# Flamingo block on one core: scores over 32 rows in pairs, one Q copy, narrow V, layer norms on GpSimd

## The chip, the cores and the metric

The kernel runs on one NeuronCore of a Trainium2 chip, as one program. The time is the device time of one execution, in microseconds. A core has five engines that run side by side, each with its own instruction stream in order: TensorE (matrix products), VectorE and ScalarE (elementwise work, both can read PSUM), GpSimd (elementwise work in SBUF, and transfers with computed addresses) and SyncE (transfers). They wait for each other through semaphores.

## The reference

Two layers over x of 64 sequences x 64 tokens x 128 channels (4096 tokens), each of them cross attention and then an expert layer, all in float32 and each added to x with a gate:

```python
x = x + tanh(g_xattn[0]) * L0_xattn(layernorm(x), ctx, ctx)   # 16 heads of 8, softmax over 64 keys
x = x + tanh(g_ffn[0])   * L0_ffn(layernorm(x))               # 2 of 8 experts, hidden 256
x = x + tanh(g_xattn[1]) * L1_xattn(layernorm(x), ctx)        # one head, similarity of 64 x 64
x = x + tanh(g_ffn[1])   * L1_ffn(layernorm(x))               # 2 of 8 experts, rank 64
```

The change touches the first line and the layer norm of the second. In the first, with H = 16 and DH = 8:

```python
wq = (q @ wq_w.T + wq_b).reshape(b, t, H, DH)    # the same for wk, wv
scores = einsum('bthd,bshd->bhts', wq, wk) / sqrt(DH)
attn = einsum('bhts,bshd->bthd', softmax(scores), wv)
out = attn.reshape(b, t, d) @ wo_w.T + wo_b
```

## The kernel before

The 4096 tokens are 32 chunks of 128. Stage A (attention, then the gate of the first expert layer) takes two chunks at a time: 16 units `u`. Stage B runs 80 blocks of 128 sorted tokens through the experts, stage C is the second attention and stage D the second expert layer (8 units of four chunks each).

In stage A one unit goes through these steps. `norm` (line 774, VectorE) subtracts the mean from the tokens and multiplies with the reciprocal root that GpSimd made (`rstd`, lines 428 to 431), one instruction per chunk, into `xn`. `a_xt` transposes them, `a_qk` (lines 1432, 1433) makes the projections Q and K in bank 4, 128 channels x 256 tokens each. `a_qks` on ScalarE copies them out. The 16 heads are four groups `g` of four: rows 32g to 32g+31 of the projections belong to group g. Q is copied in four pieces, one per group, each of them 32 rows into a tile of its own (`QT[.., g, ..]`) whose other rows hold zeros. K is copied four times over all rows (`Kb[.., j, ..]`), each copy with a mask that keeps the rows of head j of every group. So a product over 128 rows of group g's Q tile with the four K copies gives four heads' scores next to each other, 256 columns (64 keys x 4).

`a_s` (line 1442) makes the scores of one group: four products, for two sequences (`b`, the upper and the lower 64 rows of the bank) in each of two chunks (`p`), into bank g % 2. In float32 each product is recorded as two passes, so a group is 8 records. VectorE takes the maximum over each row's 64 keys (`a_max`, line 796) and subtracts it (`a_sub`, line 800) into `Pr`; ScalarE takes the exponential (`a_exp`, line 550); TensorE transposes (`a_pt`), ScalarE copies out (`a_pts`, line 556, into `PT`), and `a_pv` (line 1460) multiplies with V. V is laid out as 18 columns per pair of heads (`Vb`): for a pair of heads the keys of the even one are in rows 0 to 63 and of the odd one in rows 64 to 127, so even heads are kept in the upper half and odd heads in the lower half of 16 columns, and two more columns of ones give the sums. To get that, `a_v` (line 1425) multiplies the context with `wv_eo`, two copies of the V weights with the other heads' columns at zero, and `a_vs` (line 788) copies 512 columns from bank 5. `a_rec` and `a_nrm` divide, `a_at` and `a_y` (lines 1472, 1474) transpose and project, `a_x` (line 817) adds to `xs`.

Then the unit is gated. `sums` and `moments` (lines 756, 763) make the statistics on VectorE, GpSimd's `rstd(1, u, 2)` the reciprocal root, `r_ln` (VectorE, through line 774) the normed tokens `xr`. `r_x` and `r_lg` (TensorE) transpose them and make the logits, VectorE finds the two best experts (`largest`; `experts`, whose first instruction is `dif`, line 840), marks them (`chosen`, line 882), TensorE counts ranks (`r_rank`, lines 1496 to 1500), VectorE makes row numbers (`r_pos`, `r_own` with `ohp` and `run`, `r_keep` with `rowu`, line 905), and GpSimd sends the rows of `xr` to `sent` with four indirect transfers (`send`, line 443). GpSimd also takes a power for the second weight (`second_weight`, line 436), and in each of the first eight units it makes the low part of one expert's weights (`w12_low`, line 463, 512 columns; the high part is made by ScalarE, line 571).

The order is written out by hand. On each engine `it_a(u, s)` lists what it does in one turn, mixing the steps of units u-3 to u+3, and `pipelined` runs it for the units. In a turn TensorE does the transposes 0 and 1 of unit u and its V, then the scores of unit u+1, group by group, with the transposes, projections and gating products of other units between them, then the products with V, Q and K of unit u+2, and last the ranks of unit u-2. The scores of group 0 wait for `a_qks`, those of group g for the subtraction of group g-2 (the bank must be free). ScalarE ends its turn with the four exponentials of unit u+1 and then the Q and K copies of unit u+2. VectorE goes through maxima and subtractions 0 to 3 of unit u+1 with small gating work between them; between subtraction 2 and maximum 3 stand `a_x`, the logits' copy, `sums` and `largest`, and between maximum 3 and subtraction 3 stand `experts` and `moments`. GpSimd's turn is `rstd(1, u+1)`, `second_weight(u)`, `send(u)`, `w12_low(u)`; after unit 9 it also writes eight blocks of zeros (`zero_after(0)`, line 478).

## Time and profile before

| | |
|---|---|
| median of 3 runs | 590.03 us (589.79 to 590.3) |
| the profiled execution | 585.72 us, span 584.0 us, mean granted clock 0.974 |
| TensorE busy | 497.6 us (85%), 4438 instructions |
| TensorE weight loads | 400.6 us (69%) |
| VectorE busy | 415.6 us (71%), 1690 instructions |
| ScalarE busy | 317.2 us (54%), 775 instructions |
| GpSimd busy | 231.2 us (40%), 328 instructions |

Times in the rows are counted from the start of the span. PE is TensorE, PEld its weight loads, DVE VectorE, ACT ScalarE, POOL GpSimd. An engine's busy time overlaps the others'; what sets the time is the chain of waits between them. PEclk is the granted TensorE clock as a share of full speed (1.00 is 2.4 GHz, 0.50 is 1.2 GHz).

### The profile page before, as it was taken

Reading aid. Unit: us, or ns where it says so; the run is one execution under the profiler, and the core shown is the slowest. Engines: PE = TensorE matmul, PEld = TensorE weight load, DVE = VectorE, ACT = ScalarE, POOL = GpSimd, SP = SyncE. Lnnn points to the kernel's source line nnn. Section 1 sums busy time; section 2 is a strip of 40 time slices with the busy share of each in tenths; the row PEclk is TensorE's granted clock in tenths of the full one; section 3 lists DMA queues with packets and bytes.
Section 4 is the critical chain, followed back from the end, with each engine's and each line's share of the span. In section 5 each row is a group of like instructions: output and inputs, shape, how many; then the busy total and the mean of one; then the engine's idle time right before and its main releaser. Section 6 shows DMA issues by size and latency. Waiting matters only on the chain.

```text
span 584.0 us, 14989 instructions
## 1 busy us (share of the span) xinstructions
PE 497.6 (85%) x4438; PEld 400.6 (69%) x4439; DVE 415.6 (71%) x1690; ACT 317.2 (54%) x775; POOL 231.2 (40%) x328
## 2 busy tenths in 40 slices
PE   0479988888888888988999999896987898799997
PEld 0246666666666666766788877774875688699997
DVE  4766688878788867766775557773586665688874
ACT  1357666666666675535555555555453343355553
POOL 2610144444444355455500173745647531422230
PEclk9989999999999999979999999999899899799999
DMA  9502000000000011013452343431312210000111
GB/s 254 224 10 66 27 29 29 27 27 27 27 27 27 29 56 56 21 49 92 128 155 82 89 133 94 114 86 46 112 44 76 63 36 2 2 20 18 36 38 37
DMA packets 48120, 36.72 MB, mean 63 GB/s; under 512 B 6466, under 2 KB 43970, under 8 KB 47812
## 3 DMA queue, kind: packets, MB, share of 16 engines
q1 hardware_dynamic: 31332, 21.13, 11.9%
q0 software_dynamic: 4640, 9.45, 5.4%
q10 hardware_dynamic: 12096, 5.51, 3.3%
q8 instruction: 24, 0.39, 0.3%
q14 instruction: 28, 0.23, 0.1%
HBM read 22.44 MB, written 13.63 MB: 62 GB/s over the span
## 4 chain that ended last, share of the span: by engine, by line
PE 53%; DVE 15%; issue 12%; ACT 10%; POOL 7%; DMA 1%; POOLq 1%; DVEq 0%; ACTq 0%
PE bank L1412 12%; PE bank L1442 7%; PE bank L1602 6%; PE bank L1768 5%; ACT Kb L544 4%; PE bank L1588 4%; DVE Pr L800 3%; ACT QT L542 3%; PE bank L1706 3%; PE bank L1589 3%; PE bank L1590 3%; POOL yg L454 3%; DVE mx L796 2%; DVE dif L840 2%; PE bank L1755 2%
## 5 line engine op out<-in xcount | busy, mean ns | idle before, releaser
L443 POOL DMA_INDIRECT sent<-xr,rowu x64 | 62.7, 980 | 95.5 <-DVE rowu L905 80.8
L1442 PE MATMUL bank<-Kb,QT 128*64 128x256 f32 x512 | 72.4, 405 | 27.7 <-ACT Kb L544 25.0
L454 POOL DMA_INDIRECT yg<-done,gidx x64 | 62.8, 981 | 24.1 <-issue 17.9
L1442 PEld LDWEIGHTS bank<-Kb,QT 128*64 128x64 f32 x512 | 32.2, 140 | 49.2 <-issue 20.1
L796 DVE TENSOR_REDUCE mx<-bank 128x8 f32<-128x512 f32 x64 | 44.1, 688 | 29.6 <-PE bank L1442 29.3
L1099 DVE TENSOR_TENSOR act<-sil,bank 128x256 f32<-128x256 f32 x80 | 33.6, 420 | 32.9 <-ACT sil L603 32.0
L550 ACT ACTIVATE Pr<-Pr 128x512 f32<-128x512 f32 x64 | 36.8, 623 | 35.9 <-DVE Pr L800 35.9
L428 POOL TENSOR_TENSOR ve<-mv,half 128x4 f32<-128x4 f32 (+1 forms) x40 | 9.0, 224 | 116.3 <-DVE mv L763 116.0
L603 ACT ACTIVATE sil<-bank 128x256 f32<-128x256 f32 x80 | 30.7, 383 | 42.8 <-PE bank L1590 42.8
L1602 PE MATMUL bank<-f0w_s,aT 128*128 x320 | 49.6, 278 | 0.9 <-DVE yb L1105 0.6
L556 ACT ACTIVATE PT<-bank 128x512 f32<-128x512 f32 x64 | 36.5, 603 | 20.9 <-PE bank L1412 20.2
L800 DVE TENSOR_TENSOR Pr<-bank,mx 128x512 f32<-128x512 f32 x64 | 43.6, 681 | 0.5
L1602 PEld LDWEIGHTS bank<-f0w_s,aT 128*128 128x128 f32 x320 | 41.9, 191 | 1.7 <-issue 1.3
L1588 PE MATMUL bank<-f0w_h,xbh 128*128 x80 | 39.4, 492 | 3.6 <-DVE xbl L1094 2.0
L774 DVE TENSOR_SCALAR xn<-xs,ln 128x128 f32<-128x128 f32 (+1 forms) x96 | 33.3, 402 | 7.9 <-POOL ln L431 6.6
L1460 PEld LDWEIGHTS bank<-Vb,PT 128*64 128x64 f32 x1024 | 33.6, 138 | 6.8 <-issue 4.6
L1412 PE MATMUL bank<-cst,Pr 128*128 128x128 f32 x256 | 37.1, 279 | 1.1 <-issue 1.0
L431 POOL TENSOR_TENSOR ln<-ve,half 128x4 f32<-128x4 f32 (+3 forms) x40 | 36.4, 909 | 0.0
L1412 PE MATMUL bank<-cst,xn 128*128 128x128 f32 x96 | 17.7, 297 | 20.9 <-DVE xn L774 20.5
L1460 PE MATMUL bank<-Vb,PT 128*64 128x18 f32 x1024 | 34.5, 211 | 0.0
L690 ACT ACTIVATE hg<-bank 128x512 f32<-128x512 f32 x32 | 19.2, 599 | 27.8 <-PE bank L1757 27.7
L598 ACT ACTIVATE xbh<-bank 128x128 fp32r<-128x128 f32 x80 | 22.2, 277 | 21.6 <-PE bank L1412 15.2
(220 smaller groups left out, 1341.9 us busy)
## 6 DMA issues: line engine op xcount, KB each, us to landing
xb<-sent SPq DMA_DIRECT2D x80, 64.0 KB
done<-yb ACTq DMA_DIRECT2D x80, 64.0 KB
xs<-x_dram SPq DMA_DIRECT2D x4, 512.0 KB, 6.8
cT<-ctx_t_dram SPq DMA_DIRECT2D x16, 128.0 KB, 2.1
f0w_s<-f_w_dram SPq DMA_DIRECT2D x1, 2048.0 KB, 10.3
cT<-ctx_t_dram SPq DMA_DIRECT2D x8, 256.0 KB, 2.9
ctk<-ctx_tok_dram SPq DMA_DIRECT2D x8, 256.0 KB, 3.4
out_dram<-xs SPq DMA_DIRECT2D x8, 256.0 KB, 2.3
```

What stands on the lines that cost most here:

```text
L431: nc.gpsimd.tensor_tensor(ln[:, bass.ds(u * n, n), 1], ve[:, h, 0:n], half[:, 2:3].to_broadcast([P, n]), ALU.pow).then_inc(S(f"ln{k}"), 1)
L443: nc.gpsimd.indirect_dma_start(sent, bass.IndirectOffsetOnAxis(ap=rowu[:, s, 2 * k + c:2 * k + c + 1], axis=0), xr[:, s, c, :], None).then ...
L454: nc.gpsimd.indirect_dma_start(yg[:, s, j, :], None, done[u // (U4 // HALVES)], bass.IndirectOffsetOnAxis(ap=gidx[:, s, j:j + 1], axis=0)) ...
L550: nc.scalar.activation(Pr[:, s, g, :], Pr[:, s, g, :], ACT.Exp).then_inc(S("a_exp"), 1)
L556: nc.scalar.activation(PT[:, g, :], bank[6 + g % 2][:], ACT.Copy).then_inc(S("a_pts"), 1)
L796: nc.vector.tensor_reduce(mx[:, g, :], scores(g), AX, ALU.max).then_inc(S("a_max"), 1)
L800: nc.vector.tensor_tensor(Pr[:, s, g, :].rearrange("p (m k) -> p m k", k=L), scores(g), mx[:, g, :].unsqueeze(2).to_broadcast([P, 8, L]), ...
L1412: last = nc.tensor.transpose(dst[:, P * c:P * (c + 1)], src(c), ident)
L1442: last = mm(bank[g % 2][L * b:L * (b + 1), 256 * p:256 * (p + 1)], QT[:, s, g, t:t + L], Kb[:, s, :, t:t + L], start=True, stop=True)
L1460: last = mm(bank[5][L * b:L * (b + 1), m:m + 18], PT[:, g, c:c + L], Vb[:, s, 2 * p + b, 2 * g + h, :], start=True, stop=True)
L1588: mm(bank[1 - k][:], xbh[:, 1 - k, :], high, start=True, stop=False)
L1602: last_mm = mm(bank[2][:, 0:D], aT[:, 1 - k, j, :], f0w3_s[:, bass.ds(e, 1), j, :].rearrange("p e n -> p (e n)"), start=j == 0, stop=j == 1)
```

## The change

Five things are done together.

1. Q is copied once, all 128 rows in one instruction. The scores of group g take rows 32g to 32g+31 of Q and of K, so that the products contract over 32 rows. `a_s` now takes a pair of groups (0 and 1, or 2 and 3), 8 products in the order p, b, g; its second call waits for both subtractions of the first pair.
2. V is made from `wv_s` directly, 64 columns per product instead of 128, and VectorE's `a_vs` spreads the result over even and odd heads, multiplying with a mask.
3. The norms `a_ln` for units 4 and up and all of `r_ln` move from VectorE to GpSimd, into its turn behind `rstd`; `a_ln` runs five units ahead.
4. In TensorE's turn the scores stand in two places instead of four, and the products with V stand one by one between the transposes and the second pair.
5. The zero fills of `QT` and `wv_eo` and the copies into `wv_eo` go; GpSimd's loop over the first eight units is written out.

```diff
-        QT = sb("QT", [P, 2, NG, 2 * P])
+        QT = sb("QT", [P, 2, 2 * P])
...
+            def norm(u, dst):
+                for c in range(2):
+                    last = nc.gpsimd.tensor_scalar(dst[:, c, :], xs[:, u * 2 + c, :], ln[:, u * 2 + c, 0:1],
+                                                   ln[:, u * 2 + c, 1:2], ALU.subtract, ALU.mult)
+                return last
+
+            def a_ln(u):
+
+                pool.wait_ge(S("ln0"), 1 + U4)
+                pool.wait_ge(S("a_xt"), u - 1)
+                norm(u, xn[:, u % 2]).then_inc(S("a_ln"), 1)
+
+            def r_ln(w):
+
+                pool.wait_ge(S("ln1"), 2 + w)
+                if w >= 2:
+                    pool.wait_ge(sent_s[w % 2], (w - w % 2) * 32)
+                norm(w, xr[:, w % 2]).then_inc(S("r_ln"), 1)
+
             with pool.Fori(0, U4) as u:
                 rstd(0, u, 4)
+            a_ln(4)
             rstd(1, 0, 2)
+            r_ln(0)
...
-            def body_a(u, s, left):
-                if left:
+            def body_a(u):
+                if has(u + 1):
                     rstd(1, u + 1, 2)
+                    r_ln(u + 1)
+                if has(u + 5):
+                    a_ln(u + 5)
                 second_weight(1, u, 2)
-                send(u, s)
+                send(u, u % 2)
...
             def a_qks(u, s):
                 a.wait_ge(S("a_qk"), u + 1)
-                for g in range(NG):
-                    rows_g = slice(32 * g, 32 * (g + 1))
-                    nc.scalar.activation(QT[rows_g, s, g, :], bank[4][rows_g, 0:2 * P], ACT.Identity, bias=bqs[rows_g], scale=float(DH) ** -0.5)
+                nc.scalar.activation(QT[:, s, :], bank[4][:, 0:2 * P], ACT.Identity, bias=bqs[:], scale=float(DH) ** -0.5)
...
             def a_vs(u, s):
                 v.wait_ge(S("a_v"), u + 1)
-                nc.vector.tensor_copy(Vb[:, s, :, :, 0:16],
-                                      bank[5][:].rearrange("p (b h d) -> p b h d", b=4, d=16)).then_inc(S("a_vs"), 1)
+                nc.vector.tensor_tensor(Vb[:, s, :, :, 0:16].rearrange("p b h (e d) -> p (b h) e d", e=2),
+                                        bank[5][:, 0:2 * P].rearrange("p (m d) -> p m d", d=DH).unsqueeze(2).to_broadcast([P, 4 * NH // 2, 2, DH]),
+                                        cst[:, C_VM:C_VM + 2].unsqueeze(1).unsqueeze(3).to_broadcast([P, 4 * NH // 2, 2, DH]),
+                                        ALU.mult).then_inc(S("a_vs"), 1)
...
             def a_max(u, g):
-                v.wait_ge(S("a_s"), u * 4 + (g + 1))
+                v.wait_ge(S("a_s"), u * 2 + (g // 2 + 1))
...
-                        last = mm(bank[5][L * e:L * (e + 1), P * b:P * (b + 1)], cT[:, s, L * b:L * (b + 1)],
-                                  wv_eo[:, e, :], start=True, stop=True)
+                        last = mm(bank[5][L * e:L * (e + 1), L * b:L * (b + 1)], cT[:, s, L * b:L * (b + 1)],
+                                  wv_s[:].rearrange("p (h e d) -> p h e d", e=2, d=DH)[:, :, e, :], start=True, stop=True)
...
-            def a_s(u, s, g):
-                if g == 0:
+            def a_s(u, s, gg):
+
+                if gg == 0:
                     pe.wait_ge(S("a_qks"), u + 1)
-                wait(pe, S("a_sub"), u * 4 + (g - 1))
+                wait(pe, S("a_sub"), u * 4 + 2 * gg)
                 for p in range(2):
                     for b in range(2):
                         t = P * p + L * b
-                        last = mm(bank[g % 2][L * b:L * (b + 1), 256 * p:256 * (p + 1)], QT[:, s, g, t:t + L],
-                                  Kb[:, s, :, t:t + L], start=True, stop=True)
+                        for g in (2 * gg, 2 * gg + 1):
+                            rows_g = slice(32 * g, 32 * (g + 1))
+                            last = mm(bank[g % 2][L * b:L * (b + 1), 256 * p:256 * (p + 1)], QT[rows_g, s, t:t + L],
+                                      Kb[rows_g, s, :, t:t + L], start=True, stop=True)
...
-                if has(u + 1):
-                    a_s(u + 1, 1 - s, 1)
                 if has(u - 2):
                     r_x(u - 2, s)
                 if has(u):
                     a_pt(u, s, 2)
-                if has(u + 1):
-                    a_s(u + 1, 1 - s, 2)
-                if has(u):
+                    a_pv(u, s, 0)
                     a_pt(u, s, 3)
                 if has(u - 1):
                     a_y(u - 1)
+                if has(u):
+                    a_pv(u, s, 1)
                 if has(u - 2):
                     r_lg(u - 2)
                 if has(u + 1):
-                    a_s(u + 1, 1 - s, 3)
+                    a_s(u + 1, 1 - s, 1)
                 if has(u):
-                    a_pv(u, s, 0)
-                    a_pv(u, s, 1)
+                    a_pv(u, s, 2)
                 if has(u + 2):
                     a_qk(u + 2, s)
                 if has(u):
-                    a_pv(u, s, 2)
                     a_pv(u, s, 3)
```

VectorE's turn loses the calls of `r_ln` and of `norm` for units 4 and up, and is otherwise in the same order; the same holds for its first steps of stage B, where `r_ln` of the last two units stood.

## Rows read from the trace of the kernel before

**Rows 1.** Page, part 4: the chain that ended last, by engine and line.
```profile
PE bank L1412 12%; PE bank L1442 7%; PE bank L1602 6%; PE bank L1768 5%; ACT Kb L544 4%; PE bank L1588 4%; DVE Pr L800 3%; ACT QT L542 3%; PE bank L1706 3%; PE bank L1589 3%; PE bank L1590 3%; POOL yg L454 3%; DVE mx L796 2%; DVE dif L840 2%; PE bank L1755 2%
```

**Rows 2.** Windows of stage A: length, then busy us (instructions) per engine, clock, DMA.
```profile
23.55:251.40 227.85, 196.46 (x2403) 143.81 (x2403) 178.14 (x666) 144.71 (x300) 93.79 (x134) 0.99 0.10 32
```

**Rows 3.** Timeline of TensorE, one unit: start, length in us, operation, count, [idle before <-releaser].
```profile
205.83 1.08 PE L1442 MATMUL bank<-Kb,QT 128*64 128x256 f32 x8 [1.19 <-ACT Kb L544]
206.84 0.44 PE L1412 MATMUL bank<-cst,att 128*128 128x128 f32 x2
...
211.75 1.08 PE L1442 MATMUL bank<-Kb,QT 128*64 128x256 f32 x8
212.67 1.06 PE L1460 MATMUL bank<-Vb,PT 128*64 128x18 f32 x32
213.66 0.70 PE L1432 MATMUL bank<-xT,wq_s 128*128 128x256 f32 x2
214.20 0.59 PE L1433 MATMUL bank<-cT,wk_s 128*128 128x256 f32 x2
214.72 1.11 PE L1460 MATMUL bank<-Vb,PT 128*64 128x18 f32 x32
...
219.10 1.08 PE L1442 MATMUL bank<-Kb,QT 128*64 128x256 f32 x8 [1.10 <-ACT Kb L544]
```

**Rows 4.** Timeline of VectorE, the same unit.
```profile
206.96 0.69 DVE L796 TENSOR_REDUCE mx<-bank 128x8 f32<-128x512 f32 x1 [1.49 <-PE bank L1442]
...
209.29 0.69 DVE L800 TENSOR_TENSOR Pr<-bank,mx 128x512 f32<-128x512 f32 x1
...
210.38 0.69 DVE L796 TENSOR_REDUCE mx<-bank 128x8 f32<-128x512 f32 x1 [0.27 <-PE bank L1442]
...
213.49 0.15 DVE L840 TENSOR_TENSOR dif<-top 128x2 f32<-128x2 f32 x1
...
213.85 0.23 DVE L763 BATCH_NORM_AGGREGATE mv<-stat 128x2 f32<-128x6 f32 x2
...
215.06 0.18 DVE L882 TENSOR_TENSOR chosen<-oh 128x16 bf16<-128x16 f32 x1
```

**Rows 5.** Timeline of ScalarE, the same unit.
```profile
214.68 0.63 ACT L550 ACTIVATE Pr<-Pr 128x512 f32<-128x512 f32 x1 [1.57 <-DVE Pr L800]
215.22 1.89 ACT L542 ACTIVATE QT<-bank,bqs 32x256 f32<-32x256 f32 x4
217.12 1.93 ACT L544 ACTIVATE Kb<-bank,bkm,cst 128x256 f32<-128x256 f32 x4
```

**Rows 6.** Timeline of TensorE: the scores that open two units with w12_low.
```profile
163.00 1.08 PE L1442 MATMUL bank<-Kb,QT 128*64 128x256 f32 x8 [1.19 <-ACT Kb L544]
...
177.38 1.08 PE L1442 MATMUL bank<-Kb,QT 128*64 128x256 f32 x8 [1.65 <-ACT Kb L544]
```

**Rows 7.** Timeline of VectorE in that unit: dif.
```profile
170.67 1.19 DVE L840 TENSOR_TENSOR dif<-top 128x2 f32<-128x2 f32 x1
```

**Rows 8.** Timeline of GpSimd in that unit: w12_low.
```profile
170.55 1.28 POOL L463 TENSOR_TENSOR f0w_s<-f0w_s,f0w_h  x1
```

**Rows 9.** Timeline of GpSimd: the reciprocal root of another unit.
```profile
200.89 0.19 POOL L428 TENSOR_TENSOR ve<-mv,half 128x2 f32<-128x2 f32 x1 [1.70 <-DVE mv L763]
201.14 0.18 POOL L430 COPY ln<-mv 128x2 f32<-128x2 f32 x1
201.29 0.76 POOL L431 TENSOR_TENSOR ln<-ve,half 128x2 f32<-128x2 f32 x1
```

**Rows 10.** Timeline of TensorE: the scores that open the second and third unit.
```profile
37.55 1.71 PE L1442 MATMUL bank<-Kb,QT 128*64 128x256 f32 x8 [3.00 <-ACT Kb L544]
...
50.71 1.08 PE L1442 MATMUL bank<-Kb,QT 128*64 128x256 f32 x8 [0.87 <-ACT Kb L544]
```

**Rows 11.** Timeline of VectorE: the norm that waits behind GpSimd's zero transfers.
```profile
221.39 0.60 DVE L774 TENSOR_SCALAR xr<-xs,ln 128x128 f32<-128x128 f32 x2 [4.61 <-POOL ln L431]
```

**Rows 12.** Windows: two us in the second unit; the clock is third from the end.
```profile
39.00:41.00 2.00, 2.00 (x10) 1.06 (x10) 1.38 (x2) 0.38 (x1) 0.00 (x0) 0.50 0.00 0
```

More of the change, by code:

```diff
@@ L125, in flamingo @@
         wq_s, wk_s, wv_s, wo_s = (sb(n, [P, D]) for n in ("wq_s", "wk_s", "wv_s", "wo_s"))
-        wv_eo = sb("wv_eo", [P, 2, D])
         bqs = sb("bqs", [P, 1])
@@ L369, in _ @@
                 if u == 1:
-                    sp.wait_ge(fill, 11)
+                    sp.wait_ge(fill, 9)
                     for h in range(HALVES):
@@ L414, in _ @@
             nc.gpsimd.memset(rbias[:], 0.0).then_inc(fill, 1)
-            nc.gpsimd.memset(wv_eo[:], 0.0).then_inc(fill, 1)
             nc.gpsimd.memset(zero[:], 0.0).then_inc(fill, 1)
@@ L418, in _ @@
             nc.gpsimd.memset(chosen[:], 0.0).then_inc(fill, 1)
-            nc.gpsimd.memset(QT[:], 0.0).then_inc(fill, 1)
             nc.gpsimd.memset(w1c[:], 0.0).then_inc(fill, 1)
             pool.dma_start(f0g_s[:], f0_wg).then_inc(ld_f0g, 16)
-            pool.wait_ge(fill, 11)
+            pool.wait_ge(fill, 9)
             def rstd(k, u, n):
@@ L478, in zero_after @@
                     pool.dma_start(sent[bass.ds(r, P), :], zero[:]).then_inc(S("tails"), 16)
-            with pool.Fori(0, E // 2) as i:
-                for s in range(2):
-                    body_a(i * 2 + s, s, 2)
-                    w12_low(i * 2 + s)
-            for u in range(E, UA):
-                body_a(u, u % 2, UA - 1 - u)
+            for u in range(UA):
+                body_a(u)
+                if u < E:
+                    w12_low(u)
                 if u == UH + 1:
@@ L562, in _ @@
             a.wait_ge(prep, 3)
-            a.wait_ge(fill, 11)
+            a.wait_ge(fill, 9)
             def r_xts(v):
@@ L725, in _ @@
             v.wait_ge(ld_attn, 64)
-            v.wait_ge(fill, 11)
+            v.wait_ge(fill, 9)
             nc.vector.tensor_copy(bvb[:], colv[:, BV:BV + 1].to_broadcast([P, P]))
@@ L729, in _ @@
             nc.vector.tensor_scalar(rowv[:, R_BO:R_BO + D], rowv[:, R_BO:R_BO + D], tg[:, 0:1], None, ALU.mult).then_inc(prep, 1)
-            for e in range(2):
-                last = nc.vector.tensor_copy(wv_eo[:, e, :].rearrange("p (h e d) -> p h e d", e=2, d=DH)[:, :, e, :],
-                                             wv_s[:].rearrange("p (h e d) -> p h e d", e=2, d=DH)[:, :, e, :])
-            last.then_inc(prep, 1)
             nc.vector.tensor_copy(w1c[:].rearrange("p c m -> p (c m)")[:, 0:16:5], colv[:, W1S:W1S + 1].to_broadcast([P, 4])).then_inc(prep, 1)
@@ L870, in second_weight @@
                 nc.vector.tensor_tensor(w2, w1, pe2[:, 0:n], ALU.mult).then_inc(S("w"), 1)
-            def r_ln(w, s):
-                if not isinstance(w, int) or w >= 2:
-                    v.wait_ge(sent_s[s], (w - s) * 32)
-                norm(w, 2, xr[:, s], "r_ln", 1)
             def r_mask(w):
@@ L1006, in it_a @@
             def it_a(u, s):
-                if has(u + 3):
+                if isinstance(u, int) and u + 3 < 4:
                     wait(v, S("a_xt"), u + 2)
-                    if isinstance(u, int):
-                        v.wait_ge(S("ln0"), 2 + (u + 3) // 2 if u + 3 < 4 else 1 + U4)
+                    v.wait_ge(S("ln0"), 2 + (u + 3) // 2)
                     norm(u + 3, 2, xn[:, 1 - s], "a_ln")
@@ L1020, in it_a @@
                     r_pos(u - 3)
-                if has(u - 2):
-                    r_ln(u - 2, s)
                 if has(u - 3):
@@ L1146, in _ @@
                     r_pos(n - 2)
-                    r_ln(n - 1, (n - 1) % 2)
                     r_own(n - 2)
@@ L1159, in _ @@
                     marked(n - 1)
-                if t == 4:
-                    r_ln(n, n % 2)
                 if t == 5:
@@ L1404, in _ @@
             mm = nc.tensor.matmul
-            pe.wait_ge(prep, 7)
+            pe.wait_ge(prep, 6)
             mm(bank[7][:, 0:D], bvb[:], wo_s[:], start=True, stop=True).then_inc(prep_pe, 1)
@@ L1647, in _ @@
             pe.wait_ge(S("b_ys"), NB)
-            pe.wait_ge(prep, 10)
+            pe.wait_ge(prep, 9)
             def c_xt(u, s):
```

3 lines of the change are left out of this document (1 added, 2 removed).

## The prediction

> **What bounds the kernel now.** I read the split of the chain that ended last first: lines 1442 (scores), 544 and 542 (K and Q copies) and 800, all of stage A, make up 17% of it, and 1412 (transposes, of every stage) another 12% [rows 1]. The stage runs from 23.55 to 251.40 us; in it TensorE is busy 86% of the time, VectorE 78%, ScalarE 64%, GpSimd 41% [rows 2]. No engine is full, so the length of one unit (two chunks of 128 tokens, 16 units) is set by a cycle of waits, and I followed that cycle through one unit, engine by engine.
>
> In the unit that starts its scores at 205.83, TensorE issues without a gap from the scores of group 0 to those of group 3, 5.92 us later. VectorE takes their maximum 1.13 us after a block starts (206.96 against 205.83) [rows 3, 4]. Its last subtraction lets ScalarE exponentiate from 214.68; that engine makes four Q copies in 1.90 us (215.22 to 217.12) and four K copies in 1.98 (to 219.10), and at 219.10 TensorE may start the next scores, having waited 1.10 us [rows 3, 5]. That is a cycle of 13.27 us. While w12_low runs, the unit is 14.38 us long (163.00 to 177.38) [rows 6]. The difference is one instruction: dif on VectorE, which reads two tensors in SBUF, takes 1.19 us instead of 0.15, ending with GpSimd's 512-column subtraction, which runs from 170.55 to 171.83 [rows 4, 7, 8]. There are eight such units, one for each w12_low.
>
> **The parts, one by one.**
> *Scores in pairs.* A block of one group costs 1.01 us to the next block's start [rows 3]. It is eight passes of 256 columns (four f32 products, two passes each), so 0.126 us a pass, while a full-array product of 256 columns (Q's, 213.66 to 214.20) takes 0.27 a pass: two passes run at once, in the two column halves [rows 3]. The new block holds 16 passes in four tiles (two groups of 32 rows, two column halves), in two banks. If all four run at once it costs 1.01 for two groups; if the row groups take turns 2.02. No row shows row groups together. I take 1.01, the nearest row, because the column halves already overlap in full; 2.02 stays as a bound. The Trainium skill, TensorEngine Tiling, "Tiles operate independently" under Key Properties, says the tiles may run in parallel, and its Gotcha 1 adds that row tiles must write different PSUM banks; groups g and g+1 do. By the rule the block stays 1.01; without it 2.02, which is the rival below. No row here shows it.
>
> *New order on TensorE.* From group 0 to the second pair: 5.92, less two score blocks of 1.01, plus two of the four V products, 0.99 for both (212.67 to 213.66) [rows 3]: 4.89 us. The added wait (both subtractions of the first pair) is free: the second ends at 209.98, 4.15 us after the start [rows 4]. But VectorE, which formerly went straight on to maximum 2, now waits from about 4.15 until 4.89 + 1.13 = 6.02. Behind that maximum are queued subtraction 2, the residual add, statistics, maximum 3, dif, the moments and subtraction 3; before, the exponential started 4.30 us after this maximum (210.38 to 214.68) [rows 4, 5]. So the last exponential starts at 6.02 + 4.30 = 10.32 (8.85 before). The time TensorE saves is lost to this queue, which was hidden behind scores 2 and 3.
>
> *One Q copy.* Four copies of 32 rows take 1.90 us; the work goes by columns, so one takes 0.47. The ends lie close, 0.47 and 0.50 (a K copy, 1.98 / 4): those have 128 rows and cost hardly more than the 32-row ones [rows 5]. It lies on the cycle, 1.43 us gained.
>
> New cycle: 10.32 + 0.54 (exponential) + 0.47 + 1.98 = 13.31 us. Against the clean unit, 13.27, nothing. Against the eight units of 14.38 it is 1.07 less, if the collision goes: dif moves to 6.02 + 3.11 (213.49 less 210.38) = 9.13, while w12_low stays where the scattered rows put it, 7.55 to 8.83 after the start, since these start from row numbers made right behind maximum 0 [rows 3, 4, 6, 8]. It clears by 0.3 us. Eight units: -8.6.
>
> *Norms on GpSimd.* VectorE loses four instructions a unit, some 1.3 us, but where it then waits; worth 0 (cover: its wait for the first scores; if that cover were gone the 1.3 would count). On GpSimd each works on 128 columns: a quarter of w12_low's, 0.32; I take 0.35; the ends are 0.18 (its smallest copy) and 1.28 [rows 8, 9]. Moments are written at 6.02 + 3.47 = 9.49, the reciprocal root ends some 1.5 later (start 0.3 behind, then 1.16 from 200.89 to 202.05) [rows 4, 9], at 11.0; r_ln ends at 11.7, a_ln at 12.4, second_weight at 13.1. TensorE wants the normed tokens 1.3 us into the next unit, at 14.6, and xr 0.3 later; VectorE wants the second weight later still. So up to 0.9 us per norm is hidden; at 1.28 a_ln would be 1.5 late in each unit. VectorE's ohp, which also reads two SBUF tensors, may be held up to 0.35 there, with about 0.8 to spare. r_ln now also holds second_weight and the next sends behind its wait for sent rows, which are two units old.
>
> *V of 64 columns and the mask on VectorE.* The product halves (about -0.5 us) and lies ahead of the wait for K; worth 0 but for the last unit. The new Vb instruction is again 512 columns from PSUM, as Pr's 0.69 [rows 4]: 0. Removed fills and the wv_eo copies: 0 to -0.2, behind the loads.
>
> *Ends.* The first score wait is longer for VectorE: the second pair, cold, 1.7 us (as the block at 37.55 [rows 10]), less the Q gain: +0.4. The second unit (37.55 to 50.71 [rows 10]), without gating work, becomes 1.13 + 2.8 + 1.13 + 2.8 + 0.54 + 0.47 + 1.98 = 10.85 (four instructions of 0.7 in each 2.8): -2.3. The third -0.1. The unit with the block table gains some 0.4: its extra VectorE work partly falls into the new wait. The unit where VectorE waits 4.61 us for ln, behind GpSimd's eight zero transfers [rows 11], gains some 0.6: the root is as late, but now stops TensorE's r_x and second_weight's reader. The two remaining full units: +0.1. The last unit has no Q copy to gain and everything behind the last subtraction is 1.5 later, less 0.5 to 0.6 for V: +0.9. Sum: -8.6 + 0.4 - 2.3 - 0.1 - 0.4 - 0.6 + 0.1 + 0.9 = -10.6 us.
>
> **The clock.** TensorE's work per unit shrinks by 2.5 us and the cycle does not, so its idle time becomes long. The second pair ends 0.91 behind its start [rows 3], at 5.80; V product, Q and K (1.06), V product end at 7.9. The next thing in order, the ranks, waits for chosen: 215.24 less 210.38, so 6.02 + 4.86 = 10.9 [rows 4]. That is 2.9 us of idleness. The trace has idle 3.00 before 37.55, and then the 0.50 clock (the 1.2 GHz level) in 39 to 41 us with the block at 1.71 [rows 10, 12]; and it has 1.65 before 177.38 with no fall, the block staying at 1.08 [rows 6]. 2.9 is near the first. A fall doubles two transposes and the V product (1.55, of which 0.65 is hidden by the wait for K) and adds up to 0.7 to the first pair: between 0 and 1.6 us, I take 1.2. I expect it in a third of the twelve later units: +4.8. Forecast -5.8.
>
> **Frame.** The profiled execution took 585.72 us with a span of 584.0, so 1.72 around it; it lies 4.31 below the median of 590.03. After: 579.9 for the profiled execution, and 584.2 as median.
>
> **Rivals.**
> - *The clock never falls* (the bits of work in the gap count enough; for: 1.65 us is harmless; against: 2.9 is not like 1.65): -10.6, 579.4.
> - *The clock falls in every unit* (slower): 12 x 1.2 = 14.4, less 10.6: +3.8, 593.8. For: the idle stretch recurs in each. It decides from nine units on.
> - *Row groups take turns* (slower, and the paired scores don't do what they say): both pairs lie on the cycle, 2 x 1.01 in 15 units: +30 - 10.6 = +19, about 609. Against: the column halves overlap.
> - *The collision stays*, because w12_low or a norm still lies on dif: 8 x 1.07 back: +2.8 with the forecast's clock, -2.0 without: 588 to 593.
> - *Norms over 0.9 us each*: at 1.28, a_ln 1.5 late in eleven units: +16 - 5.8 = +10, 600.
>
> **Chances.** Forecast 0.45, clock never 0.17, clock always 0.13, turns 0.12, collision 0.08, slow norms 0.05. This kernel's measurement tells about 0.2% (1.2 us) from no change. Faster: 0.42 + 0.17 + 0.03 = 0.62; same: 0.03 + 0.01 + 0.04 + 0.03 = 0.11; slower: 0.27. Range 577 to 595: from under the warm case to above the always-cold one; turns and slow norms are left out. The forecast's own range is 580 to 588.5.
>
> **What would show it.** The paired block 1.0 us long with 16 passes (2.0: turns). Units of 13.3 us, or 14 and over where the clock row falls. VectorE idle about 1.9 us before maximum 2, released by the scores. dif 0.15 in all units. GpSimd norms of 0.3 to 0.4. One Q copy of 0.47. TensorE idle near 2.9 us ahead of the ranks. I am wrong if maximum 2 doesn't wait, or if the unit falls well under 13 us.

## The result and the profile after

| | before | after |
|---|---|---|
| median of 10 runs each | 589.91 us (586.42 to 591.79) | 637.46 us (632.0 to 640.61) |
| profiled execution | 585.72 us, span 584.0 | 647.37 us, span 645.7 |

The ratio is 1.081, 95% interval 1.0775 to 1.0844: 8% slower, where 1% faster was forecast and 595 was the upper end of the range. Executions of one kernel differ with their granted clock (0.804 in the profiled one, 0.815 to 0.838 in the timed ones), and ratios are taken over the faster of the timed executions, so they need not be the quotient of the medians.

The page of the changed kernel: the span, part 1, the granted clock in 40 slices, the chain that ended last, two groups of part 5 (busy us, mean ns of one | idle before, releaser).

```profile
span 645.7 us, 14857 instructions
PE 555.8 (86%) x4438; PEld 450.4 (70%) x4439; DVE 391.8 (61%) x1632; ACT 295.7 (46%) x727; POOL 275.0 (43%) x382
...
PEclk9965555757585858556889999999879789989999
...
PE 68%; issue 11%; DVE 10%; POOL 7%; ACT 1%; POOLq 1%; DMA 1%; DVEq 1%
...
L810 DVE TENSOR_REDUCE mx<-bank 128x8 f32<-128x512 f32 x64 | 43.8, 684 | 86.4 <-PE bank L1447 86.4
...
L1447 PE MATMUL bank<-Kb,QT 32*64 32x256 f32 x512 | 56.1, 576 | 10.3 <-DVE Pr L814 5.9
```

The clock row is the finding. From slice 3 to slice 19, which is nearly all of stage A, its digits are 5 to 8; the rest of the kernel shows mostly 8 and 9. The copies of ScalarE, which closed each unit's cycle before [rows 1, 5], are 1% of the chain now, and TensorE is 68% of it. VectorE waits 86.4 us for scores.

Windows of the changed kernel: 21 us early in stage A, two neighbouring units, and two later ones (length, busy us and instructions per engine, granted clock, DMA share, GB/s).

```profile
60.00:81.00 21.00, 21.00 (x179) 15.91 (x181) 7.66 (x16) 9.10 (x19) 2.63 (x5) 0.50 0.09 27
89.80:109.10 19.30, 18.39 (x157) 13.97 (x155) 9.49 (x39) 8.23 (x18) 10.11 (x14) 0.50 0.07 22
109.10:124.20 15.10, 12.11 (x154) 9.45 (x152) 9.72 (x39) 8.46 (x19) 10.61 (x15) 0.84 0.09 28
177.70:192.60 14.90, 11.94 (x154) 9.39 (x152) 9.75 (x39) 8.42 (x19) 10.57 (x15) 0.84 0.08 26
192.60:211.90 19.30, 18.39 (x158) 14.00 (x156) 9.49 (x39) 7.98 (x18) 9.84 (x13) 0.50 0.06 20
```

From 60 to 81 us TensorE is busy for all of the 21 us, and its clock is 0.50, the 1.2 GHz level, throughout; this is part of a low stretch from 38.5 to 110 us. Then units alternate: one of 19.3 us wholly at 0.50, one of 15 at a mean of 0.84 (0.50 at both ends, 1.00 between). Rows of both kinds, TensorE in the changed kernel (start, length, operation, count, [idle before <-releaser]):

```profile
177.70 1.42 PE L1447 MATMUL bank<-Kb,QT 32*64 32x256 f32 x16
...
183.12 1.09 PE L1447 MATMUL bank<-Kb,QT 32*64 32x256 f32 x16
184.14 0.65 PE L1465 MATMUL bank<-Vb,PT 128*64 128x18 f32 x16
...
189.08 0.19 PE L1501 MATMUL bank<-chosen,upb 128*128 128x8 bf16 x1 [2.65 <-DVE chosen L890]
...
189.69 1.94 PE L1414 MATMUL bank<-cst,Pr 128*128 128x128 f32 x8 [0.30 <-issue]
...
192.61 1.98 PE L1447 MATMUL bank<-Kb,QT 32*64 32x256 f32 x16
...
201.88 1.98 PE L1447 MATMUL bank<-Kb,QT 32*64 32x256 f32 x16
...
208.73 0.19 PE L1501 MATMUL bank<-chosen,upb 128*128 128x8 bf16 x1 [0.91 <-DVE chosen L890]
```

At full clock the pair's sixteen passes take 1.02 us to the next start (183.12 to 184.14). Ahead of the ranks TensorE idles 2.65 us; right behind, eight transposes take 1.94 us (1.06 at full clock, experiment 4's kernel), so the clock has fallen. In the next unit the second pair starts 9.27 us after the first (192.61 to 201.88), against 5.42 in the unit before. By 208.73 only 0.91 us is idle, and the clock is still down.

The same units on VectorE, on ScalarE and on GpSimd:

```profile
184.28 0.69 DVE L810 TENSOR_REDUCE mx<-bank 128x8 f32<-128x512 f32 x1 [2.06 <-PE bank L1447]
...
187.29 0.15 DVE L854 TENSOR_TENSOR dif<-top 128x2 f32<-128x2 f32 x1
...
203.93 0.69 DVE L810 TENSOR_REDUCE mx<-bank 128x8 f32<-128x512 f32 x1 [6.24 <-PE bank L1447]
```

```profile
188.48 0.63 ACT L566 ACTIVATE Pr<-Pr 128x512 f32<-128x512 f32 x1 [2.12 <-DVE Pr L814]
189.01 0.46 ACT L558 ACTIVATE QT<-bank,bqs 128x256 f32<-128x256 f32 x1
189.37 1.92 ACT L560 ACTIVATE Kb<-bank,bkm,cst 128x256 f32<-128x256 f32 x4
```

```profile
185.67 1.28 POOL L481 TENSOR_TENSOR f0w_s<-f0w_s,f0w_h 128x512 fp32r<-128x512 f32 x1
...
189.21 1.58 POOL L456 TENSOR_SCALAR xr<-xs,ln 128x128 f32<-128x128 f32 x2
```

VectorE's wait before maximum 2 is 2.06 us at full clock and 6.24 at half. The exponential follows that maximum by 4.20 us, the one Q copy takes 0.36 us to K's start (189.01 to 189.37), dif takes 0.15, a norm on GpSimd 0.79 (two in 1.58).

**Where the 61.7 us of span went.** From the first unit's scores to the sixteenth's there were 216.5 us before (23.55 to 240.01) and 259.7 after (22.28 to 281.98): +43.2, less 1.3 for the earlier start. From the sixteenth's to the first expert product: 12.7 before (to 252.66), 27.4 after (to 309.4): +14.8. From there to the end +5.0 (331.3 to 336.3). So all but 5 us was lost in stage A: in 15 unit intervals of 17.3 us on average in place of 14.4, and then in the last unit.

### The profile page after: what moved, and what is told of

It reads as the page before. It is cut to its first block, busy times and chain, and to the rows that moved or that the text cites. A ratio compares the mean times of both kernels' runs of the same rounds, so it can differ in the third digit from the quotient of the medians.

```text
span 645.7 us, 14857 instructions
## 1 busy us (share of the span) xinstructions
PE 555.8 (86%) x4438; PEld 450.4 (70%) x4439; DVE 391.8 (61%) x1632; ACT 295.7 (46%) x727; POOL 275.0 (43%) x382
## 4 chain that ended last, share of the span: by engine, by line
PE 68%; issue 11%; DVE 10%; POOL 7%; ACT 1%; POOLq 1%; DMA 1%; DVEq 1%
PE bank L1414 18%; PE bank L1447 8%; PE bank L1603 5%; PE bank L1465 5%; PE bank L1769 4%; PE bank L1589 4%; PE bank L1707 3%; PE bank L1590 3%; PE bank L1591 3%; POOL yg L451 2%; PE bank L1427 2%; PE bank L1494 2%; DVE Pr L814 2%; PE bank L1479 2%; PE bank L1756 1%
## 5 line engine op out<-in xcount | busy, mean ns | idle before, releaser
L810 DVE TENSOR_REDUCE mx<-bank 128x8 f32<-128x512 f32 x64 | 43.8, 684 | 86.4 <-PE bank L1447 86.4
L566 ACT ACTIVATE Pr<-Pr 128x512 f32<-128x512 f32 x64 | 38.5, 626 | 96.1 <-DVE Pr L814 96.1
L1465 PEld LDWEIGHTS bank<-Vb,PT 128*64 128x64 f32 x1024 | 50.4, 190 | 24.4 <-issue 23.7
L1447 PE MATMUL bank<-Kb,QT 32*64 32x256 f32 x512 | 56.1, 576 | 10.3 <-DVE Pr L814 5.9
L1414 PE MATMUL bank<-cst,Pr 128*128 128x128 f32 x256 | 59.8, 395 | 1.1 <-issue 1.0
L1465 PE MATMUL bank<-Vb,PT 128*64 128x18 f32 x1024 | 57.1, 252 | 0.0
L572 ACT ACTIVATE PT<-bank 128x512 f32<-128x512 f32 x64 | 36.9, 606 | 23.9 <-PE bank L1414 23.9
L1414 PEld LDWEIGHTS bank<-cst,Pr 128*128 128x128 f32 x256 | 46.0, 207 | 2.4 <-issue 1.3
L1447 PEld LDWEIGHTS bank<-Kb,QT 32*64 32x64 f32 x512 | 23.4, 195 | 23.5 <-issue 8.9
L1414 PE MATMUL bank<-cst,xn 128*128 128x128 f32 x96 | 20.2, 327 | 21.1 <-DVE xn L786 19.0
L428 POOL TENSOR_TENSOR ln<-ve,half 128x2 f32<-128x2 f32 (+2 forms) x40 | 36.6, 916 | 0.0
L1769 PE MATMUL bank<-f1w_s,PT 128*128 128x128 f32 x256 | 33.7, 275 | 0.0
```

What stands on the lines that cost most here:

```text
L566: nc.scalar.activation(Pr[:, s, g, :], Pr[:, s, g, :], ACT.Exp).then_inc(S("a_exp"), 1)
L572: nc.scalar.activation(PT[:, g, :], bank[6 + g % 2][:], ACT.Copy).then_inc(S("a_pts"), 1)
L810: nc.vector.tensor_reduce(mx[:, g, :], scores(g), AX, ALU.max).then_inc(S("a_max"), 1)
L1414: last = nc.tensor.transpose(dst[:, P * c:P * (c + 1)], src(c), ident)
L1447: last = mm(bank[g % 2][L * b:L * (b + 1), 256 * p:256 * (p + 1)], QT[rows_g, s, t:t + L], Kb[rows_g, s, :, t:t + L], start=True, stop=True)
L1465: last = mm(bank[5][L * b:L * (b + 1), m:m + 18], PT[:, g, c:c + L], Vb[:, s, 2 * p + b, 2 * g + h, :], start=True, stop=True)
```

## The experiments

Fourteen kernels ran in four sets, each beside the kernel before on the same chip (589.06, 589.43, 589.87 and 588.75 us). Two theories of the clock stand against each other. R: products over 32 rows don't hold TensorE's clock up. O: the idle stretch ahead of the ranks (2.65 us now) drops it and keeps it down.

**1. Only the rows, in the kernel before.**

```diff
-    ... QT[:, s, g, t:t + L], Kb[:, s, :, t:t + L] ...
+    ... QT[rows_g, s, g, t:t + L], Kb[rows_g, s, :, t:t + L] ...   # rows_g = 32 g to 32 g + 31
```

> The kernel before, its order of work unchanged; only the scores read 32 rows of Q and K instead of 128 (the Q tile keeps its zero rows, nothing else moves). Instruction counts and waits are the same, so without an effect on the clock it takes the time of before. Theory R (passes over 32 rows do not hold the TensorE clock up): more of stage A at the 0.50 clock than the one stretch of before (37.9 to 41.3 us), time up by 10 to 50 us. Theory O (the idle stretch ahead of the ranks and the V products spread over the turn let the clock fall and keep it down): time of before within 0.3%, clock 1.00 after 41 us.

Measured: 631.07 us, ratio 1.0676 (1.0607 to 1.0744). Apart from these two slices it is the kernel before, with four score blocks, four Q copies and its own order. Its windows and TensorE's rows:

```profile
83.00:102.00 19.00, 19.00 (x137) 13.66 (x137) 10.32 (x41) 9.28 (x20) 6.99 (x9) 0.50 0.05 15
103.00:119.00 16.00, 14.14 (x166) 9.92 (x164) 13.24 (x48) 9.96 (x22) 6.92 (x9) 1.00 0.11 35
120.00:133.00 13.00, 13.00 (x97) 9.42 (x98) 6.34 (x26) 5.04 (x10) 6.78 (x9) 0.50 0.06 20
```

```profile
113.26 0.18 PE L1497 MATMUL bank<-chosen,upb 128*128 128x8 bf16 x1 [0.34 <-DVE chosen L882]
...
117.14 1.08 PE L1443 MATMUL bank<-Kb,QT 32*64 32x256 f32 x8 [1.16 <-ACT Kb L544]
118.15 0.44 PE L1412 MATMUL bank<-cst,att 128*128 128x128 f32 x2
...
118.74 1.08 PE L1443 MATMUL bank<-Kb,QT 32*64 32x256 f32 x8
...
121.19 1.97 PE L1443 MATMUL bank<-Kb,QT 32*64 32x256 f32 x8
```

At full clock a block costs what it cost with 128 rows (1.01, 117.14 to 118.15), and a unit at full clock but for its first 4 us takes 14.4 us (ranks at 98.84 and 113.26), as the longer units before. But the clock falls at about 119.8, in a unit whose longest idle stretches are 1.16 and 0.36 us; the kernel before has such a wait of 1.10 to 1.65 us in its units at full clock [rows 3, 6]. And in 19 us of unbroken work it does not come back. That unit, most of it at half clock, takes 20.2 us (ranks at 113.26 and 133.43). R holds; the rows alone cost 7%.

**2. Sixty-four rows.** The same with `rows_g` the half of the array in which the group's 32 rows lie; TensorE's turns of stage A are also written out here instead of looped.

> The kernel before, with the scores over 64 rows of the zero-padded Q tile and of K (the half that holds the group), and TensorE's turns of stage A written out instead of looped; order and waits unchanged. Theory R (what holds the clock up goes by the rows a pass uses): between 128 rows (589) and 32 rows (631): some low stretches in stage A, 592 to 620. Theory M (it is the row-tiled form as such that counts for less, whatever its height): as with 32 rows, 625 to 640. A threshold that 64 rows still clear would give 589.

Measured: 623.72 us, ratio 1.0575 (1.0527 to 1.0623). Hardly better than 32 rows, and above the 592 to 620 expected if the effect went by the number of rows. In its trace a stretch of 40 us (129 to 169) with TensorE busy throughout stands at 0.50.

**3. The other way: 128 rows in the changed kernel,** with the zeroed `QT` of four groups and four Q copies again, pairs and all else kept.

> The changed kernel with one part undone: the paired scores contract over 128 rows, from zero-padded Q tiles made in four copies. The blocks of a pair then cost about 2.0 us instead of 1.0 and the Q copies 1.4 us more, so at full clock a unit is 13.3 + 1.4 + 2.0 = 16.7 us and the time some 610 us at any clock share of before. Theory R: the clock comes back soon after each fall, so that the low stretches in stage A are a few us each, and the time is about 610. Theory O: the order and the idle stretch are the same, so the clock stays low for whole units and the time is far above 640 (units of 21 us and more, 670).

Measured: 658.52 us, ratio 1.1187 (1.1142 to 1.1233): not the 610 that R expected, and nearer to O's 670. Nearly every unit has a low stretch, but of 6.8 to 10.3 us, where the changed kernel's lasted 23.9. So over full rows the clock does come back sooner, and still the time is longer; experiment 6 takes this apart.

**4. Idle products that fill the stretch.** In the changed kernel, behind the last product with V, whose results nobody reads:

```diff
+                if has(u):
+                    for _ in range(4):
+                        mm(bank[6][:, 0:256], ident, cst[:, 0:256], start=True, stop=True)
                 if has(u - 2):
                     r_rank(u - 2)
```

> The changed kernel with four idle products per unit (identity times constants, 128 rows, 256 columns, 0.54 us each at full clock) behind the last product with V, where TensorE would wait 2.65 us for the ranks; nothing reads them. Theory O (the idle stretch lets the clock fall): it stays up, units of 13.3 to 13.7 us, 580 to 590. Theory R: the scores remain light elsewhere in the turn, but four full products a unit count: the clock falls less often than in the changed kernel; 590 to 625, with some low stretches left. No effect, or slower than 637 (fillers at half clock add 2 us to a unit): the clock doesn't go by this either.

Measured: 592.35 us, ratio 0.9968 (0.9929 to 1.0007). More work on the busiest engine gives back 45 us (637.46 to 592.35); 592 is at the lower end of R's range and just above O's. A window and rows of its TensorE:

```profile
60.00:210.00 150.00, 137.50 (x1806) 106.97 (x1799) 107.98 (x434) 87.71 (x185) 102.93 (x135) 1.00 0.11 33
```

```profile
158.60 0.18 PE L1501 MATMUL bank<-chosen,upb 128*128 128x8 bf16 x1 [0.73 <-DVE chosen L890]
...
160.94 1.09 PE L1447 MATMUL bank<-Kb,QT 32*64 32x256 f32 x16
...
166.04 1.09 PE L1447 MATMUL bank<-Kb,QT 32*64 32x256 f32 x16
...
169.28 1.99 PE L1553 MATMUL bank<-cst 128*128 128x256 f32 x8
172.02 0.18 PE L1501 MATMUL bank<-chosen,upb 128*128 128x8 bf16 x1 [0.74 <-DVE chosen L890]
```

The clock is 1.00 for 150 us and the unit 13.42 us (ranks at 158.60 and 172.02). But this run alone doesn't separate R from O: the idle stretch shrank to 0.73, and work over all rows was added. Hence the next. Nor does the clock stay up to the end. In the unit of the zero transfers it falls during one idle stretch of 3.67 us (experiment 7 tells why that is there) and stays down for 20 us (217.2 to 237.2), past the slow pair of scores at 226.83:

```profile
219.91 0.69 PE L1414 MATMUL bank<-cst,xn 128*128 128x128 f32 x2 [3.67 <-POOL xn L456]
...
226.83 1.98 PE L1447 MATMUL bank<-Kb,QT 32*64 32x256 f32 x16
...
238.57 1.09 PE L1447 MATMUL bank<-Kb,QT 32*64 32x256 f32 x16
```

**5. Idle products over 32 rows and 64 columns of the array.**

```diff
-                        mm(bank[6][:, 0:256], ident, cst[:, 0:256], start=True, stop=True)
+                        mm(bank[6][0:L, 0:256], ident[0:32, 0:L], cst[0:32, 0:256], start=True, stop=True)
```

> The changed kernel with four idle products a unit, as in the run before that gave back the 45 us, but each contracted over 32 rows (32x64 weights, 32x256 columns) in place of 128. They stand in the same place and take the same time (about 2 us a unit at full clock, on one row group, so one after another), so TensorE's idle stretch ahead of the ranks is as short as there (about 0.7 us). If the idle stretch lets the clock fall (theory O), this gives 592 as there. If the clock is held up only by products over all 128 rows (theory R), the four products add work and no clock: low stretches in every second unit as in the changed kernel, units of about 15 and 20 us or all of them slow: 637 to 665.

Measured: 653.15 us (618.61, 648.38, 657.92 and 668.23; they scatter too widely for an interval. The lowest lies 21 us above the highest of experiment 4, 597.13, but also 19 below the changed kernel's 637.46). Its windows:

```profile
130.00:172.00 42.00, 42.00 (x311) 29.37 (x310) 18.77 (x75) 17.76 (x37) 21.30 (x28) 0.50 0.06 19
```

The products stand in the same place and the idle stretch at full clock is as short (0.79 against 0.73), but TensorE is busy for 42 us on end at 0.50. Filling the time did not hold the clock; filling it with products over the whole array nearly did. These products differ from those of experiment 4 in two ways, 32 rows for 128 and 64 output columns for 128 (`ident[0:32, 0:L]`), and the run doesn't tell them apart. For the rows by themselves experiment 1 is the clean test: its scores have 64 such columns before and after.

**6. Both remedies crossed.** (a) Experiment 1 with the four idle products of 128 rows; (b) experiment 3 with them.

> The kernel before with scores over 32 rows (631 by itself, units of 14.3 us at full clock and 20.3 at half) and four idle products of 128 rows a unit after the last product with V. That kernel's idle stretches at full clock are at most 0.3 us ahead of the ranks. Theory R (what counts is the share of work that is over all rows): the clock stays up, the unit is 14.4 to 15.3 us (2.0 us of idle products beside 1.9 us of idle time), 592 to 605. Theory O (idle stretches): there is none worth covering, the clock still falls: 630 to 650.

> The changed kernel with scores over 128 rows again (four Q copies a unit; 658 by itself, units of 18.2 to 19.4 us with a low stretch of 6.8 to 10.3 us in each, behind an idle stretch of 3.7 us ahead of the ranks), and four idle products of 128 rows in that idle stretch. If the idle stretch is what drops the clock where the scores are over all rows (theory O for this form), the clock stays up and a unit comes to about 15.3 to 16.3 us: 600 to 620. If the low stretches have another cause, the clock falls as before: 650 to 670.

Measured: (a) 617.04 us, ratio 1.0433 (1.0377 to 1.0489), against 631 without: the direction of R, but short of the 592 to 605 expected. The clock still falls in stretches of 10 to 17 us (in the profiled execution 0.928 on average, against 0.872). (b) 644.98 us, ratio 1.0958 (1.0888 to 1.1029), against 658.52: low stretches become rare. In experiment 3 the clock fell at about 181.9, 199.0 and 219.5, in or right behind idle stretches of 3.74 us ahead of the ranks (at 181.44, 200.77 and 219.00). So where the rows are full, long idle stretches do drop the clock. O has its part, worth 13 us there. The rest is the cycle itself. A window and rows of (b), TensorE:

```profile
150.00:230.00 80.00, 64.02 (x735) 51.39 (x732) 47.36 (x181) 41.24 (x87) 46.02 (x59) 1.00 0.07 23
```

```profile
163.09 1.99 PE L1449 MATMUL bank<-Kb,QT 128*64 128x256 f32 x16 [1.61 <-ACT Kb L563]
165.01 0.44 PE L1417 MATMUL bank<-cst,att 128*128 128x128 f32 x2
...
169.10 2.00 PE L1449 MATMUL bank<-Kb,QT 128*64 128x256 f32 x16
...
176.91 0.18 PE L1503 MATMUL bank<-chosen,upb 128*128 128x8 bf16 x1 [1.83 <-DVE chosen L893]
...
180.81 1.99 PE L1449 MATMUL bank<-Kb,QT 128*64 128x256 f32 x16 [2.01 <-ACT Kb L563]
```

A unit is 17.72 us at full clock (163.09 to 180.81), 4.3 more than in experiment 4. The second pair starts 6.01 after the first, not 5.10; maximum 2 follows its start by 2.03, not 1.16 (the pair takes 1.92, not 1.02); four Q copies are back, +1.43; and a later second weight of VectorE (kept_w, two inputs in SBUF) now meets w12_low and takes 1.19 in place of 0.15. Together 0.91 + 0.87 + 1.43 + 1.04 = 4.25. So with full rows the clock can be kept and the paired order is slow; 32 rows make it quick and lose the clock. The second weight in (b), while w12_low runs (171.62 to 172.90):

```profile
171.74 1.19 DVE L887 TENSOR_TENSOR kept_w<-kept_w,pe 128x2 f32 x1
```

**7. Norms back on VectorE, in the changed kernel; and norms alone on GpSimd, in the kernel before.**

```diff
-            a_ln(4)                       # on GpSimd, and r_ln(0)
...
-                    r_ln(u + 1)
-                if has(u + 5):
-                    a_ln(u + 5)
+                if has(u - 2):            # on VectorE, as before; a_ln likewise
+                    r_ln(u - 2, s)
```

> The changed kernel with all layer norms of stage A back on VectorE. Theories R and O alike say that they have no part in it: same clock pattern, time within 1% of the changed kernel (630 to 642). A third theory (N: norms of 0.78 us on GpSimd lengthen the unit and with it TensorE's idle stretch) expects the clock to hold and 600 or less.

> The kernel before with the norms of units 4 and up and of the gate on GpSimd, and GpSimd's loop written out. VectorE waits where the norms stood, so units stay 14.4 and 13.3 us; GpSimd's norms take 0.78 each and shift nothing that is late. The unit behind the eight zero transfers may gain up to 1 us. 586 to 590, clock as before. If GpSimd's longer turn moved w12_low off dif, 580.

Measured: 628.31 us, ratio 1.0667 (1.063 to 1.0704), some 9 us better than the change, but far from the 600 or less of the theory that slow norms drop the clock; and 595.58, ratio 1.0125 (1.0083 to 1.0167), not the 586 to 590 expected. Norms on GpSimd cost 6 to 7 us by themselves. In that second kernel, TensorE:

```profile
159.97 1.94 PE L1427 MATMUL bank<-cst,Pr 128*128 128x128 f32 x8 [0.37 <-issue]
...
219.63 1.08 PE L1457 MATMUL bank<-Kb,QT 128*64 128x256 f32 x8 [1.10 <-ACT Kb L565]
...
224.75 0.69 PE L1427 MATMUL bank<-cst,xn 128*128 128x128 f32 x2 [3.67 <-POOL xn L459]
225.37 1.98 PE L1457 MATMUL bank<-Kb,QT 128*64 128x256 f32 x8
228.50 1.08 PE L1457 MATMUL bank<-Kb,QT 128*64 128x256 f32 x8
```

a_ln now stands behind the eight zero transfers in GpSimd's queue, and TensorE's transposes of x wait 3.67 us for it, once. The unit's ranks follow the last ones by 18.72 us, where it was 15.06 before. Behind this idle stretch the clock is low for 3.4 us (224.9 to 228.3). In experiment 4's kernel the same stretch of 3.67 us was followed by 20 us at half clock. The two kernels differ in more than the rows, but this is what R expects: an idle stretch drops the clock in both, and with 32-row scores it takes far longer to come back.

Two more units have a stretch of 3.4 us at half clock (159.97 shows one) that the profile of before has not. That can't be put down to the norms: the profile of experiment 8, a kernel as fast as the one before, has two as well (from 93.5 and 151.5 us), and the profiled execution of before had a mean clock of 0.974, its executions beside experiments 7 and 8 mostly 0.962 to 0.965.

**8. V of 64 columns alone, in the kernel before.**

> The kernel before with V alone changed: products of 64 columns from wv_s and the mask on VectorE. The product lies ahead of a wait for K, the new VectorE instruction takes 0.69 as the old one: time of before within 0.3%, unless the shorter product lets the clock fall too (a light load theory, R widened to columns): then low stretches in stage A and 2% or more.

Measured: 589.71 us, ratio 1.000 (0.9978 to 1.0022). Worth nothing, as costed.

**9. Products with V back behind the second pair, in the changed kernel.**

> The changed kernel with the four products with V put back where they stood (two behind the second pair of scores, two behind Q and K). The second pair starts 1.0 us earlier, so a unit at full clock is 12.3 us instead of 13.3, if w12_low (until 8.8 us) doesn't now meet dif (at 8.1). Theory O: with the V products together the clock comes back sooner; most of stage A is at 1.00 and the time is 580 to 600. Theory R: the low clock stays for whole units as in the changed kernel; 625 to 640.

Measured: 616.44 us, ratio 1.0445 (1.0384 to 1.0506). The second pair comes sooner and the idle time is spread otherwise: low stretches of 10.3 us, high ones of 6.8, and units of 17.0 to 17.4 in place of 19.3 and 15 by turns. Neither theory expected this time (O 580 to 600, R 625 to 640). With w12_low ahead of the sends as well and four or six idle products:

> The best of the paired forms that the runs point to: the changed kernel with the products with V back behind the second pair, w12_low ahead of the sends on GpSimd (so that it no longer holds VectorE's small subtraction), and the four idle products of 128 rows. At full clock the second pair starts about 1 us sooner in the unit than in the changed kernel, so a unit of 12.3 to 12.9 us against 13.4 with the idle products alone: 592 less 16 times 0.5 to 1.1 = 574 to 584, if the clock stays up (theory R). If it falls in some units, 590 to 610.

> The paired form with the products with V behind the second pair, w12_low ahead of the sends and six idle products a unit in place of four. With four, a unit at full clock took 11.9 to 12.5 us and the clock was low for about 7 to 10 us in every second or third unit (602). Two more take 1.0 us of TensorE, of which about 0.8 us was idle a unit. Theory R: the clock falls less often; if it stays up, units of 12.6 to 13.2 us and 575 to 588; if it falls as often, 605 to 615.

Measured: 602.01 us, ratio 1.0123 (1.006 to 1.0186), and 607.35, ratio 1.0336 (1.0253 to 1.042). With four, units are as short as 11.9 us at full clock (ranks at 127.52 and 139.38), but 16 to 18 where it is down, and 20 us at full clock are followed by 7 to 10 at half. Two more idle products bring no gain that can be told (597 to 611 us, against 593 to 604). No paired form that ran is clearly faster than the kernel before; the nearest is experiment 4's, ratio 0.9968 (0.9929 to 1.0007).

**10. The gain without the cost: only w12_low ahead of the sends, in the kernel before.**

```diff
-                    body_a(i * 2 + s, s, 2)
-                    w12_low(i * 2 + s)
+                    body_a(i * 2 + s, s, 2, w12_low)   # called ahead of send
```

> The kernel before with only w12_low moved ahead of the sends on GpSimd. VectorE's small subtraction (1.19 us when it collides, 0.15 else) is then free in eight units: 8 x 1.04 = 8.3 us less, 581 to 583, if nothing else takes its place. If TensorE's idle stretch ahead of the ranks lets the clock fall in some units, or w12_low collides with another instruction of VectorE: 586 to 592.

Measured: 582.73 us, ratio 0.9868 (0.9837 to 0.9898): 7.1 us faster than before, the best kernel of this study. VectorE and GpSimd in it:

```profile
125.67 0.15 DVE L841 TENSOR_TENSOR dif<-top 128x2 f32<-128x2 f32 x1
```

```profile
118.59 1.27 POOL L463 TENSOR_TENSOR f0w_s<-f0w_s,f0w_h  x1 [3.63 <-ACT f0w_h L572]
```

w12_low now ends at 119.86, 5.8 us ahead of dif, which keeps its 0.15 us, and the units with w12_low take 13.35 us (ranks at 114.59 and 127.94) where they took 14.38 [rows 6]. TensorE's clock stays at 1.00 from 50 to 210 us.

## Why the prediction was wrong

The cycle at full clock was worked out nearly rightly, the norms not quite, and the clock was wrong.

- *Scores in pairs*: forecast 1.01 us, measured 1.02, so both row groups and both column halves run at once. The trace agrees with the Trainium skill, TensorEngine Tiling, "Tiles operate independently" under Key Properties, on which the prediction drew. The rival "row groups take turns" is out.
- *New order*: second pair after 4.89; measured 5.10 at full clock (experiment 4), 5.42 in the changed kernel's unit that starts at half clock. Maximum 2 waits 2.06 us for it, forecast about 1.9; from it to the exponential 4.20, forecast 4.30.
- *One Q copy*: 0.46 long, 0.36 to the next start; forecast 0.47.
- *The unit*: forecast 13.31 us at full clock; 13.42 with the clock held there (experiment 4).
- *The collision*: forecast to go in eight units, -8.6 us. dif takes 0.15 us in the row shown and no more than 0.17 in any unit; undone alone (experiment 10), it is worth 7.1. The rival "the collision stays" is out.
- *Norms on GpSimd*: forecast 0.35 each, measured 0.79, above the value taken and within its bounds and within the 0.9 that is hidden: the estimate by a quarter of w12_low's columns was too low by half. The step "worth 0" failed in another place. In the unit of the zero transfers a gain of 0.6 us was put down, on the ground that the root is as late as before. But a_ln, which TensorE's next unit waits for, moved behind those transfers too: 3.67 us. By experiment 7 the norms cost 6 to 9 us in all, in the two kernels.
- *V of 64 columns*: forecast 0, measured 0.0 (within 0.2%).
- *The clock*: this is the step that failed, at three points. Forecast was that an idle stretch of 2.9 us drops it (2.65 came), in a third of the units, for about 1.2 us each, +4.8 in all; the rival had it in every unit, +14.4. Measured: idle products that hold it up for most of stage A give 45 us. The frequency was wrong: low stretches touch every unit. The length was wrong: a fall was priced as two transposes, a product and up to 0.7 us of the first pair, as if it were over by then, like the one in the kernel before, whose block at 37.55 was slow and the one at 50.71 quick [rows 10]. Here it lasts 23.9 us (188.6 to 212.5, by the granted clock), one whole unit and parts of two, and the first one 71 us (38.5 to 110). Everything TensorE does then takes twice as long and comes to lie on the cycle. And the cause was sought in one place only. The prediction counted what the 32 rows do to a block's duration, never to the clock. Experiments 1 and 2 show that fewer rows alone bring the clock down for 13 to 41 us at a time.

The upper end of the range, 595, rested on the price of one fall from the one low stretch that the old profile had. That row was of a kernel whose scores are over 128 rows; it could not bound what a fall costs in one whose scores are not. How far each cause goes in the changed kernel itself is partly open. The rows are shown sufficient (7% alone) and the idle stretch is shown to matter over full rows (13 us in experiment 6b). Both seem to act in the changed kernel: from 110 us on its clock falls at the ends of the idle stretches of 2.65 us (120.5, 154.5, 188.6, 223.0), and it is the return that takes so long. Experiment 6a, with idle products in a kernel without long idle stretches, recovers only 14 of 42 us, while the same products recover 45 of 48 us in the changed kernel. The shorter time that the paired scores take there (2 blocks, not 4) fits this, but it wasn't tested by itself.

## What to carry to other kernels

Before contracting over fewer rows to save time or copies, try what the granted clock does, by slicing the operands alone: experiment 1 would have shown 7% of loss. In the changed kernel the block was as quick as forecast and the kernel 8% slower, because much of the engine's work ran at 1.2 GHz. Price a fall of the clock not by the one fall seen in the old trace but by a whole cycle at half speed, and read the granted clock beside the busy share: 100% busy at 0.50 is no full engine. An instruction moved to another queue is as late as the worst thing ahead of it there, in the one unit in which that stands.

## What the runs showed of the hardware

- TensorE, busy without a gap, stayed at half clock for long stretches where its scores are over 32 or 64 rows: 21 us in the changed kernel, 42 with idle products of 32 rows, 40 with scores over 64. The Trainium skill, TensorE: Matmul & The Clock Gate, "What's actually happening", says that "the default state is throttled, and activity releases the throttle"; in these traces busy time alone did not release it, and in the changed kernel added products over the whole array mostly did.
- Four tiles (two row groups of 32, two column halves) run at once in f32: sixteen passes of 256 columns in 1.02 us, while eight in two column halves took 1.01 [rows 3].
- Adding 2 us of useless products a unit made a kernel 45 us faster (637.46 to 592.35).
- GpSimd's subtract and multiply by two values per row takes 0.79 us for 128 columns, while its subtraction of two tensors takes 1.28 for 512: 6.2 and 2.5 ns a column.
- Two small instructions of VectorE with two inputs in SBUF took 1.19 us in place of 0.15 where they met w12_low on GpSimd: dif before [rows 7], kept_w in experiment 6b. Moving the one instruction of GpSimd was worth 7.1 us.
- An idle stretch of 3.67 us was followed by 3.4 us at half clock in a kernel with scores over 128 rows (experiment 7) and by 20 us in one with scores over 32 (experiment 4).
